# A two-layer graph kernel: node groups on steps of their own, index work two steps later, half of the dst rows normalised by ScalarE

**Profile.** How to read it: one execution, slowest core, us unless ns; L and a number is a source line. 1 busy time by engine, 2 the same in 40 slices (tenths; PEclk the granted TensorE clock), 3 DMA queues, 4 the chain that set the end, 5 groups by cost and what they waited for, 6 DMA issues and landing times.

```text
span 1241.7 us, 21525 instructions
## 1 busy us (share of the span) xinstructions
PE 894.5 (72%) x5427; PEld 714.0 (58%) x5427; DVE 877.1 (71%) x3684; ACT 824.5 (66%) x2192; POOL 765.4 (62%) x810
## 2 busy tenths in 40 slices
PE   1487777878787878787773277777777778777772
PEld 1476766767666767676662155555555545555551
DVE  4787999999999999999976345555455555555541
ACT  0687787777787877777761267666676766766661
POOL 7576656565656665656300377777777777777543
PEclk9998999999999999999995577677677776777775
DMA  5277777778678886778742222223222232322210
GB/s 153 78 251 263 239 246 253 253 263 257 232 248 263 265 263 228 258 243 270 236 175 83 88 77 88 84 84 89 80 88 85 92 84 79 91 84 85 70 42 20
DMA packets 138723, 199.56 MB, mean 161 GB/s; under 512 B 23888, under 2 KB 94675, under 8 KB 138604
## 3 DMA queue, kind: packets, MB, share of 16 engines
q1 hardware_dynamic: 113388, 149.31, 37.1%
q0 software_dynamic: 25216, 48.88, 13.2%
HBM read 110.50 MB, written 90.42 MB: 162 GB/s over the span
## 4 chain that ended last, share of the span: by engine, by line
DVE 38%; PE 28%; ACT 14%; issue 9%; DMA 6%; SPq 2%; POOL 1%; DVEq 0%; ACTq 0%; POOLq 0%
PE bank L810 6%; PE bank L807 5%; DVE stats L1140 5%; PE bank L820 4%; DMA out_x<-xn 4%; DVE mg L1290 4%; DVE sel L1256 4%; PE bank L792 4%; PE bank L800 3%; DVE xn L1170 3%; DVE dnorm L1163 3%; ACT soft L963 3%; ACT soft L965 3%; ACT soft L967 3%; DVE stats L1147 2%
## 5 line engine op out<-in xcount | busy, mean ns | idle before, releaser
L536 POOL DMA_INDIRECT xs<-in_x,gsrc x197 | 187.4, 951 | 168.8 <-ACT snorm L865 119.2
L566 POOL DMA_INDIRECT x1s<-x_rows,gx x197 | 189.1, 960 | 148.3 <-DMA x_rows<-xdst 88.5
L573 POOL DMA_INDIRECT out_x<-xdst,sidx x197 | 196.3, 997 | 87.7 <-issue 64.7
L542 POOL DMA_INDIRECT xdst<-in_x,gdst x197 | 189.5, 962 | 60.1 <-issue 60.1
L820 PE MATMUL bank<-msg,same 128*128 128x128 f32 x394 | 107.2, 364 | 120.8 <-ACT msg L974 119.6
L820 PEld LDWEIGHTS bank<-msg,same 128*128 128x128 f32 x394 | 84.9, 253 | 176.1 <-issue 165.4
L855 ACT ACTIVATE nnorm<-xn,nmr,rstd 128x128 f32<-128x128 f32 x392 | 160.5, 480 | 0.0
L883 ACT ACTIVATE hT<-bank 128x512 f32<-128x512 f32 (+1 forms) x198 | 111.9, 586 | 71.5 <-PE bank L626 66.6
L748 PE MATMUL bank<-mg,sel 128*128 128x129 f32 x394 | 92.2, 318 | 77.5 <-DVE sel L1256 49.6
L671 PE MATMUL bank<-src_w,hT 128*128 128x128 f32 x784 | 111.5, 287 | 28.5 <-DVE xn L1170 28.5
L1383 DVE SCALAR_TENSOR_TENSOR act<-bank,b_col,soft 128x512 f32<-128x512 f32 (+1 forms) x50 | 37.2, 743 | 123.4 <-ACT soft L967 123.4
(11 more groups left out here) (188 smaller groups left out, 2397.3 us busy)
## 6 DMA issues: line engine op xcount, KB each, us to landing
xn<-in_x SPq DMA_DIRECT2D x49, 512.0 KB, 3.7
x_rows<-xn SPq DMA_DIRECT2D x49, 512.0 KB
out_x<-xn SPq DMA_DIRECT2D x49, 512.0 KB
edge_attr_transposed<-eaT SPq DMA_DIRECT2D x49, 256.0 KB
drow<-mirrored_dst SPq DMA_DIRECT2D x98, 128.0 KB, 3.4
x_rows<-xdst SPq DMA_DIRECT2D x49, 256.0 KB
eaT<-edge_attr_transposed SPq DMA_DIRECT2D x49, 256.0 KB, 3.7
eab<-in_edge_attr SPq DMA_DIRECT2D x48, 256.0 KB
```

Source lines behind the costliest of these rows:

```text
L536: pool.indirect_dma_start(xs[:, b, t, :], None, x, bass.IndirectOffsetOnAxis(gsrc[:, k:k + 1], 0)).then_inc(got_src[b], 16)
L542: pool.indirect_dma_start(xdst[:, k, :], None, x, bass.IndirectOffsetOnAxis(gdst[:, k:k + 1], 0)).then_inc(got_dst[b], 16)
L566: pool.indirect_dma_start(x1s[:, r, t, :], None, x1_rows, bass.IndirectOffsetOnAxis(gx1[:, k:k + 1], 0)).then_inc(got_x1[r], 16)
L573: pool.indirect_dma_start(out, bass.IndirectOffsetOnAxis(sidx[:, k:k + 1], 0), xdst[:, k, :], None, bounds_check=N - 1, oob_is_err=False). ...
```

**Old kernel.**

| | before |
|---|---|
| time, median of 3 runs | 1241.23 us (1238.79 to 1241.25) |
| profiled execution: time, span | 1243.5 us, 1241.7 us |
| PE, busy share of the span | 72% |
| DVE | 71% |
| ACT | 66% |
| POOL (gathers and scatters) | 62% |

**Reference program.**

```python
h = jnp.maximum(_layernorm(x), 0.0)
# layer 0: attention over the edges of a node
hs = h @ w.T; rh = edge_attr @ w_r.T
e = leaky_relu((hs @ a0)[src] + (hs @ a1)[dst] + rh @ a2)
alpha = softmax of e over the edges with the same dst
agg = segment_sum(alpha[:, None] * (hs[src] + rh), dst)
x = x + relu(where(deg > 0, agg + hs @ loop_w, hs))
# layer 1: messages filtered by the edge attributes
h = jnp.maximum(_layernorm(x), 0.0)
W = ssp(ssp(edge_attr @ w1.T + b1) @ w2.T + b2)
x = x + segment_sum((h[src] @ fc1_w.T) * W, dst)
```

**Change tried.** Four things change, all of them in layer 0 and ahead of it.

- Node groups get steps of their own (`node_steps`): the first one a lead step -1 that has no edge group, 44 spread over the 50 edge steps (six of these have none), the last four the drain steps 50 to 53.
- The index work of edge group g (`mark_ahead`, `distances`, `mark_side`, `counts`) runs in step g + 2.
- The rows for the run tables are loaded ahead of the weights and the run tables are made first; the weight tables follow behind the first node statistics, and the step and row tables come at the end of step 0.
- Two of the four dst tiles of a step are normalised by ACT (`normalize_dst`), the other two by DVE as before.

```diff
+INDEX_LAG = 2
+ACT_DST = 2
...
+    FIRST = -1
+    LATE_NODES = 4
+    free = GN - 1 - LATE_NODES
+    node_steps = [FIRST] + [(i * GE) // free for i in range(free)] + [GE + i for i in range(LATE_NODES)]
+    assert len(node_steps) == GN == len(set(node_steps))
+    node_at = {c: n for n, c in enumerate(node_steps)}
+    SETS = max(node_steps) + 1
+    assert SETS >= GE and SETS + 1 < END
+
+    def part(c):
+
+        return (0 if c in node_at else NT), (LT if 0 <= c < GE else NT)
+
+    def dst_act(g):
+
+        return sum(max(nt(i) - ET + ACT_DST, 0) for i in range(g))
+
+    def dst_dve(g):
+
+        return tiles_to(g) - dst_act(g)
...
+            sp.wait_ge(s_pads, 5)
+            edges_of(pre_i, dst, 0, 0, HT - 1, s_rows, 1)
+            edges_of(pre_i, dst, 1, HT - 1, LATE + 1, s_rows)
+
+            def column_of(tile, p0, h, first, count):
+                sp.dma_start(tile[p0:p0 + count, h:h + 1], bass.AP(dst.tensor, first, [[TE, count], [1, 1]]),
+                             allow_slow_non_contiguous=True).then_inc(s_rows, 16)
+
+            column_of(prev_i, 1, 0, TE - 1, HT - 1)
+            column_of(prev_i, 0, 1, HT * TE - 1, LATE + 1)
+            column_of(next_i, 0, 0, TE, HT)
+            column_of(next_i, 0, 1, (HT + 1) * TE, LATE)
+
...
-            def store_nodes(g):
-                if 0 <= g < GN:
+            def store_nodes(c):
+                if c in node_at:
+                    g = node_at[c]
...
-            load_src(0)
-            load_parts(0)
             load_fresh(0)
-            for c in range(END + 1):
+            for c in range(FIRST, END + 1):
                 load_rows(summed_at.get(c + 1))
                 store_x1(summed_at.get(c - 1))
-                load_src(c + 1)
-                if c + 2 < GE:
+                load_src(c + 1 - INDEX_LAG)
+                if 2 <= c + 2 < GE:
                     load_edges(c + 2)
                 store_ea(c)
                 store_nodes(c - 1)
-                load_parts(c + 1)
+                load_parts(c + 1 - INDEX_LAG)
                 if c > 0 and c % BATCH == 0:
                     load_fresh(c // BATCH)
-                load_nodes(c + 3) if c > 0 else None
+                if c - 1 in node_at:
+                    load_nodes(node_at[c - 1] + 4)
...
-            pe.wait_ge(s_run, 33)
...
             def turn_dst(g):
-                pe.wait_ge(s_nd, tiles_to(g + 1))
+                pe.wait_ge(s_nd, dst_dve(g + 1))
+                wait(pe, s_nda, dst_act(g + 1))
...
-                if g < GE:
+                if 0 <= g < GE:
                     n = nt(g) * P
+                    if g == 0:
+                        pe.wait_ge(s_run, 33)
...
-                    wait(pe, s_sd, softmax_read(g))
+                    wait(pe, s_sd, softmax_read(g + INDEX_LAG))
...
-            for c in range(END):
-                edges, gc = c < GE, summed_at.get(c)
+            for c in range(FIRST, END):
+                edges, gc = 0 <= c < GE, summed_at.get(c)
                 before = summed_at.get(c - 1)
                 shared = before + 1 if before is not None else 0
                 node_half(c - 1, 1)
                 if edges:
                     turn_src(c)
                     turn_dst(c)
-                counts(c - 1, shared)
+                counts(c - INDEX_LAG - 1, shared)
                 sum_tile(gc, 0)
                 if edges:
                     turn_ea(c)
                 softmax_mid(c)
+                turn_nodes(c, 0)
                 if edges:
-                    turn_nodes(c, 0)
                     pair(c, 0)
                 sum_tile(gc, 1)
                 if edges:
                     pair(c, 1)
-                    distances(c)
-                    turn_nodes(c, 1)
+                distances(c - INDEX_LAG)
+                turn_nodes(c, 1)
+                if edges:
                     pair(c, 2)
                 sum_tile(gc, 2)
                 if edges:
                     pair(c, 3)
-                    node_half(c, 0)
+                node_half(c, 0)
                 sum_tile(gc, 3)
                 softmax_late(c)
...
+            def normalize_dst(g):
+                if g < GE and nt(g) > ET - ACT_DST:
+                    b = g % 2
+                    act.wait_ge(s_newt, 5 * (g - FIRST + 1))
+                    wait(act, s_tp, turned(g - 1, 1) if g else 0)
+                    for t in range(ET - ACT_DST, nt(g)):
+                        i = NT + ET + t
+                        act.activation(dnorm[:, t, :], xdst[:, tiles_to(g) + t, :], ACT.Identity,
+                                       bias=nmr[:, b, i:i + 1], scale=rstd[:, b, i:i + 1]).then_inc(s_nda, 1)
...
+                normalize_dst(c + 1)
...
             run_tables()
-            step_tables()
-            row_tables()
...
+            def weight_tables():
+
+                dve.wait_ge(s_w, 16 * 9)
+                dve.wait_ge(s_const, 10)
...
             def normalize(g):
                 if g < GE:
                     b = g % 2
-                    dve.wait_ge(s_newt, 5 * (g + 1))
+                    dve.wait_ge(s_newt, 5 * (g - FIRST + 1))
                     wait(dve, s_tp, turned(g - 1, 1) if g else 0)
-                    for t in range(nt(g)):
+                    for t in range(min(nt(g), ET - ACT_DST)):
                         i = NT + ET + t
                         v.tensor_scalar(dnorm[:, t, :], xdst[:, tiles_to(g) + t, :], rstd[:, b, i:i + 1],
                                         nmr[:, b, i:i + 1], ALU.mult, ALU.add).then_inc(s_nd, 1)
...
-            for g in range(2):
-                edge_stats(g)
-                node_stats(g)
-                edge_moments(g)
-            newton(0, s_guess, s_newt, 0, LT, nothing)
-            normalize(0)
-            for c in range(END):
+            node_stats(FIRST)
+            step_moments(FIRST)
+            src_stats(0)
+            weight_tables()
+            newton(FIRST, FIRST, s_guess, s_newt, *part(FIRST), nothing)
+            dst_stats(0)
+            node_stats(0)
+            step_moments(0)
+            for c in range(FIRST, END):
                 before, after = summed_at.get(c - 1), summed_at.get(c + 1)
                 weights(before)
-                if c == GE + 1:
+                if c == GE + INDEX_LAG + 1:
                     read_counts()
 
                 def between(k):
-                    (lambda: take_scores(c - 1), lambda: mark_ahead(c, 0), lambda: mark_ahead(c, 1),
+                    (lambda: take_scores(c - 1), lambda: mark_ahead(c - INDEX_LAG, 0), lambda: mark_ahead(c - INDEX_LAG, 1),
                      lambda: set_ones(c - 1))[k]()
 
                 invert(before)
                 take_shares(before)
-                if c + 1 < GE:
-                    newton(c + 1, s_guess, s_newt, 0, LT, between)
+                if c + 1 < SETS:
+                    newton(c + 1, FIRST, s_guess, s_newt, *part(c + 1), between)
                 else:
                     for k in range(4):
                         between(k)
@@ -1356,15 +1409,19 @@
                 normalize(c + 1)
                 combine(c - 1, 1)
                 softmax_mid(c)
-                if c + 2 < GE:
-                    edge_stats(c + 2)
-                    node_stats(c + 2)
-                    edge_moments(c + 2)
-                mark_side(c)
+                src_stats(c + 2)
+                dst_stats(c + 2)
+                node_stats(c + 2)
+                step_moments(c + 2)
+                mark_side(c - INDEX_LAG)
                 select(after)
                 combine(c, 0)
                 softmax_late(c)
-                if c == GE + 1:
+                if c == 0:
+                    step_tables()
+                    row_tables()
+                    assert ran[0] == 33
+                if c == GE + INDEX_LAG + 1:
                     find_x1_rows()
...
```

More of the change, by code:

```diff
@@ L260, in gnn_kernel @@
         s_nd = sem("dst_rows_normed")
+        s_nda = sem("dst_rows_normed_by_act")
         s_nn = sem("nodes_normed")
@@ L314, in gnn_kernel, with stats_to, turned @@
         put = sem("out_scattered")
[L316 to L322, removed]
+        stats_done, turns_done = {}, {}
+        n_stats = n_turns = 0
+        for c in range(FIRST, SETS):
+            n_stats += (2 * nt(c) if 0 <= c < GE else 0) + (NT if c in node_at else 0)
+            stats_done[c] = n_stats
+            for i in range(5):
+                if (0 <= c < GE) if i < 3 else (c in node_at):
+                    n_turns += 1
+                    turns_done[c, i] = n_turns
+        def stats_to(c):
+            return stats_done[c]
+        def turned(c, i):
+            return turns_done[c, i]
         def products(g, r):
@@ L330, in added @@
             return 2 * g + min(2, nt(g))
+        LAST_TURN = turned(GE - 1, 2)
         LAST_PRODUCT = products(GE - 1, 1)
@@ L390, in _ @@
             load_nodes(1)
[L393 to L404, removed]
             load_edges(1)
```

(133 more changed lines are left out.)

**Forecast.** VectorE, busy 144.04 of 150 us, was taken to pace layer 0's steady part. The terms -20 - 15 + 12 - 6 + 7 = -22 us gave 1219 us, range 1203 to 1236.

**Effect.** Run time went up by 1.2%.

The changed kernel takes 1255.69 us (median of 4 runs, 1252.37 to 1257.35) against 1240.96 us (4 runs) for the kernel before on the same chip: ratio 1.0119, 95% interval 1.0092 to 1.0146. It is slower by about 15 us. The profiled execution took 1252.37 us, with a span of 1250.6 us; that of the kernel before took 1243.5 us, so the traces divide 8.9 us of the 15.

What follows compares the result with a forecast made beforehand.

Steps and rivals of the forecast that it cites:

- a gain of 0.45 us in each of 44 steps, 20 us, from the dst tiles: Layer 0 steps with both kinds of work: moving two of four dst tiles off VectorE saves 0.45 us each, 20 us.
- the strongest way to the other side: Layer 0: ScalarE or buffer reload paces steps at 12.5 us or above, drain grows 20 us; about 1250 us; slower 0.09.
- Five fewer node groups in the edge steps, 15 us: Layer 0 edge steps: five more without a node group, each sparing VectorE 3.0 us, 15 us less.
- The drain grows by 12 us: Layer 0 drain: four node groups placed between links of the serial sum chain lengthen its steps by 12 us in all.
- Tables and the first group give 6 us: Front of layer 0: index tables leaving it and the earlier first node group save an estimated 6 us.
- The reload of a node buffer holds the steps near 12 us, 7 us off: Layer 0 node steps: store and reload, 13.5 us from sums to next statistics, holds steps near 12 us; gain cut 7 us.

**Why the prediction was wrong.**

It forecast 1219 us and a gain of 22 us; the kernel became 15 us slower.

**Main cause: two dst tiles a step were put into ScalarE's order ahead of a short copy that TensorE waits for.** The four sums over equal dst of a step are a chain on TensorE: each needs the last row of the sum ahead, which ScalarE copies in 0.25 us. In a step of the kernel before the third copy started 3.1 us behind the start of its sum; in a step of the changed kernel, with the two tiles (0.9 us) ahead of it too, 4.2 us. TensorE stood still until then, 1.27 us before and 2.41 us after. The next step's transposes, which ScalarE waits for, lie behind that on TensorE, so the delay goes round in a ring. From 200 to 500 us TensorE waited 31.3 us before such sums in the kernel before and 47.2 us in the changed one.

With only those tiles taken back to VectorE, the changed kernel took 1241.8 us, 1.0002 of the kernel before, against 1.0119 for the whole change, and the wait was 32.5 us; with only that split in the kernel before, it took 1271.4 us, 1.0266, and the wait was 51.8 us. With the whole change kept and only the copy of the third sum's last row (and the eviction beside it) moved ahead of four node tiles in ScalarE's order, it took 1229.1 us, 0.9919, and the wait was 16.8 us. The last run has the same instructions, so how much ScalarE does is not what cost the time; the order is. Not run were the dst tiles behind the copy, and the earlier copy without the split. TensorE's granted clock was lower in the changed kernel as well, 0.92 against 0.98 from 250 to 400 us; what that costs was not measured apart. The Trainium skill, "TensorE: Matmul & The Clock Gate", in the table that opens it, gives ScalarE's queue as strictly first in, first out; the trace agrees: in the step of the changed kernel the row was ready by 311.1 us and was copied at 314.95, when the tiles ahead of it were done.

**The step that failed: a gain of 0.45 us in each of 44 steps, 20 us, from the dst tiles.** In its place the split cost 14 us within the change (1255.7 against 1241.8 us) and 30 us by itself (1271.4 against 1241.2 us). The prediction took 0.55 us off VectorE, since VectorE was busy 144.04 of 150 us, and put 1.0 us on ScalarE, since that was busy 115.39 of 150 us. Busy time was compared where a chain decides. ScalarE already waited 32.2 us in 24 steps for TensorE's transposes, most of it in front of the first evictions of a step: its free time lay inside a ring with TensorE and could not take work that stood elsewhere in the ring. Steps with a node group grew from 12.45 us to 12.96 us with the whole change and to 13.35 us with the split alone. VectorE fell from 96% to 87% busy, with waits of 29.8 us from 200 to 500 us, 4.2 us before, that end in ScalarE's copy and TensorE's transposes. The Trainium skill, "Perfetto Trace Analysis", section "Identifying the Most-Contended Engine", advises to optimise the engine with the highest occupancy first; here that was VectorE, and relieving it in this place cost 30 us by itself, so the measurement decides against reading the page's rule without the waits. The prediction did name ScalarE as a pace-setter, as the strongest way to the other side, at 1250 us, but gave all ways of getting slower 0.09.

**Five fewer node groups in the edge steps, 15 us.** This depends on what sets the pace. Four of the five lie in the 40 steps from 9 to 49. With the dst tiles split, these steps took 531.1 us when only that was changed and 512.7 us with the rest of the change too: 18.4 us less. In one run two of the groups were put back there, and the steps took 8.7 us longer. With the dst tiles on VectorE they took 497.4 us, against 496.0 before: nothing. There a step without a node group still took 11.65 us on average, against 12.54 with one (12.45 before); a group's work is spread over neighbouring steps (statistics two steps ahead, normalisation one ahead, products and sums in its own and the next). Why the rest of the 15 us did not come there either is not settled; TensorE's granted clock was below 0.95 in 18 of 39 of these steps, against 6 of 39 in the kernel before.

**The drain grows by 12 us.** Right: 47.8 to 58.4 us, 10.6 us. With one late node group it was 48.9 us in one run, so the groups cause it and not the later index work.

**Tables and the first group give 6 us.** Too small: step 0 came 10.2 us earlier, and by step 9 it was 16.3 us, in part because step 8 has no node group; with one put back there, in one run, it was 11.3 us.

**The reload of a node buffer holds the steps near 12 us, 7 us off.** It did not in the changed kernel: VectorE's node statistics waited 0.0 us for loads from 200 to 500 us. With the copy earlier, two such stores, of 8.36 and 9.12 us, stand in the chain that ended last in that stretch, so there the reload may count again; what it cost was not measured.

In sum, the parts other than the split cancelled: the ratio without the split is 1.0002, in its trace 12.8 us gained by step 9, 1.4 us lost from there to step 49 and 12.4 us lost in the drain. The split then made the whole slower.

**What to carry to other kernels.**

An engine's busy share does not say whether it can take more work: before work is moved to the engine with the lower share, find what ends its waits, what its later instructions release, and which of these the new work will stand ahead of. Small copies that release another engine are worth placing ahead of bulk work; here moving one of 0.25 us, with the eviction beside it, ahead of four tiles took the changed kernel from 1255.7 to 1229.1 us. When a profile puts a wait down to one engine, compare the times: here a sum that started 0.35 us behind each copy was put down to VectorE. Work moved to a drain that is a serial chain is not free: four node groups, about 12 us of VectorE's time (3.0 us each, by its groups in the trace before), cost 10.6 us there.

**What the runs showed of the hardware that was not expected.**

TensorE's granted clock fell behind the wait for the copy. Three stretches of one step of the kernel after, ahead of that wait (2.41 us), in it and behind it: window, length, busy us (instructions) of TensorE, its weight loads, VectorE, ScalarE and POOL, granted clock, DMA share, GB/s.

```profile
308.90:312.80 3.90, 3.90 (x33) 3.35 (x31) 3.76 (x17) 3.90 (x12) 1.91 (x2) 1.00 0.94 255
312.90:315.30 2.40, 0.00 (x0) 0.03 (x1) 0.69 (x1) 2.40 (x8) 1.89 (x2) 1.00 0.97 388
315.40:318.90 3.50, 3.50 (x19) 3.22 (x19) 2.83 (x13) 1.49 (x6) 2.81 (x3) 0.62 0.58 176
```

TensorE was busy, then idle for 2.4 us, and then, though busy throughout, ran at a mean granted clock of 0.62, so mostly at 1.2 GHz: the eight node products took 1.67 us, where eight at full clock took 1.06 just before the wait, and the transposes that ScalarE waits for come behind them. With the copy earlier in ScalarE's order, the same wait was 0.86 us in a step, and the clock stayed at full behind it:

```profile
294.00:297.30 3.30, 2.53 (x20) 2.07 (x20) 3.07 (x14) 2.53 (x9) 2.48 (x3) 1.00 0.92 353
```

From step 9 to 48 the mean clock of a step was below 0.95 in 6 of 39 steps before and in 25 of 39 after; such steps took 13.3 us on average in both, the others 12.3 and 12.2 us. How much of that difference the clock itself costs was not measured apart: a long wait lengthens the step by itself, and with the copy earlier 16 of 39 steps were still below 0.95.
